# First edge stage of a graph network: groups of eight tiles in two buffers in place of groups of four in four

### What does this kernel compute?

```python
r = silu(edge_rbf @ M1); r = silu(r @ M2); r = silu(r @ M3)
tpw = (r @ M4).reshape(-1, 4, C)          # one row of 4 x 64 weights for each edge
x0, x1 = up0[snd], up1[snd]               # rows of the source nodes: 64 and 64 x 3
m0e = tpw[:, 0] * x0 * sh0 + tpw[:, 3] * einsum('ecx,ex->ec', x1, sh1) * inv3
m1e = tpw[:, 1][:, :, None] * x0[:, :, None] * sh1[:, None, :] + tpw[:, 2][:, :, None] * x1 * sh0
msg0 = segment_sum(m0e, rcv, num_segments=n)
msg1 = segment_sum(m1e, rcv, num_segments=n)
```

### What does the change do?

The stage walks the tiles in 52 groups of eight. Records and rows have two buffers of eight tiles, in place of four buffers of four; the other buffers double in size, and the PSUM sums take two sets of four banks in place of two sets of two. Every VectorE instruction other than the additions of sums now covers eight tiles. The eight additions of a group stand between them in runs of one, three, two and two; each waits for the one before it.

```diff
+WT = 2 * GT
+WG = SLOTS // WT
...
+class Wide:
+
+    def __init__(self, it, c):
+        self.g = it * 2 + c
+        self.slot = self.two = c % 2
+        self.use = it + (c // 2 + 1)
...
-        w = [tb(f"rec{s}", [L, GT, RW]) for s in range(UNROLL)]
-        x = [tb(f"x{s}", [L, GT, D]) for s in range(UNROLL)]
-        prod = [tb(f"prod{s}", [L, GT, 3, C]) for s in range(2)]
...
-        pss = [loc.enter_context(nc.psum_tensor(f"e1_pss{s}", [128, 2, 512], F32)) for s in range(2)]
+        w = [tb(f"rec{s}", [L, WT, RW]) for s in range(2)]
+        x = [tb(f"x{s}", [L, WT, D]) for s in range(2)]
+        prod = [tb(f"prod{s}", [L, WT, 3, C]) for s in range(2)]
...
+        pss = [loc.enter_context(nc.psum_tensor(f"e1_pss{s}", [128, 4, 512], F32)) for s in range(2)]
...
-                with sp.Fori(0, G // UNROLL) as it:
-                    for c in range(UNROLL):
-                        e = Turn(it, c)
+                with sp.Fori(0, WG // 2) as it:
+                    for c in range(2):
+                        e = Wide(it, c)
                         sp.wait_ge(w_free, 1)
                         sp.sem_inc(w_free, -1)
-                        sp.dma_start(w[e.slot][:, :, :], rows[:, bass.ds(e.g * GT, GT), :]).then_inc(w_in[e.slot], 16)
+                        sp.dma_start(w[e.slot][:, :, :], rows[:, bass.ds(e.g * WT, WT), :]).then_inc(w_in[e.slot], 16)
...
-                pool.sem_inc(x_free, UNROLL)
+                pool.sem_inc(x_free, 2)
...
                         pool.wait_ge(w_in[e.slot], 16)
                         pool.sem_inc(w_in[e.slot], -16)
                         idx = w[e.slot][:, :, :].bitcast(I32)
-                        for j in range(GT):
+                        for j in range(WT):
                             pool.indirect_dma_start(x[e.slot][:, j, :], None, S.table1,
                                                     bass.IndirectOffsetOnAxis(idx[:, j, D:D + 1], 0)).then_inc(x_in[e.slot], 16)
...
-                pe.sem_inc(w_free, UNROLL)
+                pe.sem_inc(w_free, 2)
                 pe.sem_inc(prod_free, 2)
...
-                    for j in range(GT):
+                    for j in range(WT):
                         to = pss[s][0:P, j // 2, (j % 2) * D:(j % 2 + 1) * D]
...
+                def added(b, bucket, j):
+                    add_sum(nc, S.agg, pss, b, j, bucket[j]).then_inc(s_acc, 1)
...
                     if sums:
                         bucket = tile_buckets(nc, S, b)
-                        add_sum(nc, S.agg, pss, b, 0, bucket[0]).then_inc(s_acc, 1)
-                    TT(same[e.two][:, :, :], bc(S.lanes[:, :], GT, 1), bc(ww[:, :, D + 4], P, 2), ALU.is_equal)
-                    nc.vector.tensor_copy(S.take[:, bass.ds(e.g * GT, GT)].unsqueeze(2), ww[:, :, :].bitcast(I32)[:, :, D:D + 1])
+                        added(b, bucket, 0)
+                    TT(same[e.two][:, :, :], bc(S.lanes[:, :], WT, 1), bc(ww[:, :, D + 4], P, 2), ALU.is_equal)
+                    nc.vector.tensor_copy(S.take[:, bass.ds(e.g * WT, WT)].unsqueeze(2), ww[:, :, :].bitcast(I32)[:, :, D:D + 1])
                     if sums:
                         done(s_acc)
-                        add_sum(nc, S.agg, pss, b, 1, bucket[1]).then_inc(s_acc, 1)
+                        added(b, bucket, 1)
+                        done(s_acc)
+                        added(b, bucket, 2)
+                        done(s_acc)
+                        added(b, bucket, 3)
...
                     if sums:
                         done(s_acc)
-                        add_sum(nc, S.agg, pss, b, 2, bucket[2]).then_inc(s_acc, 1)
+                        added(b, bucket, 4)
+                        done(s_acc)
+                        added(b, bucket, 5)
...
                     if sums:
                         done(s_acc)
-                        add_sum(nc, S.agg, pss, b, 3, bucket[3]).then_inc(s_acc, 1)
+                        added(b, bucket, 6)
+                        done(s_acc)
+                        added(b, bucket, 7)
```

More of the change, by code:

```diff
@@ L758, in tile_buckets @@
 def tile_buckets(nc, S, e):
-    _, values = nc.values_load_multi_w_load_instructions(S.bucket[0:1, bass.ds(e.g * GT, GT)], engines=DVE_ONLY, min_val=0, max_val=NT - 1,
+    _, values = nc.values_load_multi_w_load_instructions(S.bucket[0:1, bass.ds(e.g * WT, WT)], engines=DVE_ONLY, min_val=0, max_val=NT - 1,
                                                             skip_runtime_bounds_check_because="the tile table is clamped to NT - 1 where it is made")
@@ L777, in sem @@
             return S.signals.get("e1", n)
-        w = [tb(f"rec{s}", [L, GT, RW]) for s in range(UNROLL)]
-        x = [tb(f"x{s}", [L, GT, D]) for s in range(UNROLL)]
-        prod = [tb(f"prod{s}", [L, GT, 3, C]) for s in range(2)]
[L781 to L784, removed]
-        pss = [loc.enter_context(nc.psum_tensor(f"e1_pss{s}", [128, 2, 512], F32)) for s in range(2)]
-        w_in, x_in = [sem(f"record_in{s}") for s in range(UNROLL)], [sem(f"gathered{s}") for s in range(UNROLL)]
+        w = [tb(f"rec{s}", [L, WT, RW]) for s in range(2)]
+        x = [tb(f"x{s}", [L, WT, D]) for s in range(2)]
+        prod = [tb(f"prod{s}", [L, WT, 3, C]) for s in range(2)]
+        same = [tb(f"same{s}", [L, WT, P]) for s in range(2)]
+        ma = [tb(f"msg_a{s}", [L, WT, C + D]) for s in range(2)]
+        mb = [tb(f"msg_b{s}", [L, WT, D]) for s in range(2)]
+        q = tb("q", [L, WT, C])
+        pss = [loc.enter_context(nc.psum_tensor(f"e1_pss{s}", [128, 4, 512], F32)) for s in range(2)]
+        w_in, x_in = [sem(f"record_in{s}") for s in range(2)], [sem(f"gathered{s}") for s in range(2)]
         w_free, x_free, x_ready, prod_ready, prod_free, msg_ready, sum_ready, sum_free = (sem(n) for n in (
@@ L794, in _ @@
                 rows = S.rec[0:SLOTS * L, :].rearrange("(t p) d -> p t d", p=L)
-                with sp.Fori(0, G // UNROLL) as it:
-                    for c in range(UNROLL):
-                        e = Turn(it, c)
+                with sp.Fori(0, WG // 2) as it:
+                    for c in range(2):
+                        e = Wide(it, c)
                         sp.wait_ge(w_free, 1)
                         sp.sem_inc(w_free, -1)
-                        sp.dma_start(w[e.slot][:, :, :], rows[:, bass.ds(e.g * GT, GT), :]).then_inc(w_in[e.slot], 16)
+                        sp.dma_start(w[e.slot][:, :, :], rows[:, bass.ds(e.g * WT, WT), :]).then_inc(w_in[e.slot], 16)
             @block.gpsimd
             def _(pool):
-                pool.sem_inc(x_free, UNROLL)
-                with pool.Fori(0, G // UNROLL) as it:
-                    for c in range(UNROLL):
-                        e = Turn(it, c)
+                pool.sem_inc(x_free, 2)
+                with pool.Fori(0, WG // 2) as it:
+                    for c in range(2):
+                        e = Wide(it, c)
                         pool.wait_ge(x_free, 1)
@@ L834, in sums @@
                     ins.then_inc(sum_ready, 1)
-                with pe.Fori(0, G // 2) as it:
+                with pe.Fori(0, WG // 2) as it:
                     for c in range(2):
@@ L842, in body @@
                 def body(it, c):
-                    e = Turn(it, c)
-                    act.wait_ge(x_in[e.slot], 16 * GT * e.use)
+                    e = Wide(it, c)
+                    act.wait_ge(x_in[e.slot], 16 * WT * e.use)
                     act.sem_inc(x_ready, 1)
@@ L847, in body @@
                     act.sem_inc(prod_free, -1)
-                    nc.scalar.copy(S.geo[:, bass.ds(e.g * GT, GT), :], w[e.slot][:, :, D + 4:D + 9])
-                    for j in range(GT):
+                    nc.scalar.copy(S.geo[:, bass.ds(e.g * WT, WT), :], w[e.slot][:, :, D + 4:D + 9])
+                    for j in range(WT):
                         for k in range(3):
@@ L853, in body @@
                     ins.then_inc(prod_ready, 1)
-                with act.Fori(0, G // UNROLL) as it:
-                    for c in range(UNROLL):
+                with act.Fori(0, WG // 2) as it:
+                    for c in range(2):
                         body(it, c)
@@ L865, in done @@
                     dve.sem_inc(s, -1)
+                def added(b, bucket, j):
+                    add_sum(nc, S.agg, pss, b, j, bucket[j]).then_inc(s_acc, 1)
                 def body(it, c, sums=True):
-                    e, b = Turn(it, c), Turn(it, c - 2)
+                    e, b = Wide(it, c), Wide(it, c - 2)
                     ww, xx, m, v, p = w[e.slot], x[e.slot], ma[e.two], mb[e.two], prod[e.two]
@@ L906, in _ @@
                 body(0, 1, False)
-                with dve.Fori(0, G // UNROLL - 1) as it:
-                    for c in range(2, 2 + UNROLL):
+                with dve.Fori(0, WG // 2 - 2) as it:
+                    for c in range(2, 4):
                         body(it, c)
[L910 to L913, removed]
+                body(0, WG - 2)
+                body(0, WG - 1)
+                for c in range(WG - 2, WG):
```

(3 more changed lines are left out.)

### What does the profiler show before the change?

The page is one execution under the profiler, slowest core; times in us unless marked ns, Lnnn a source line. Parts: engine busy times, 40 slices in busy tenths (PEclk is TensorE's granted clock), DMA queues, the critical chain, the costliest instruction groups (busy, mean ns, idle before and its releaser), DMA issues. The chain is left out here.

```text
span 3272.7 us, 48095 instructions
## 1 busy us (share of the span) xinstructions
PE 2490.2 (76%) x10991; PEld 1884.2 (58%) x10992; DVE 1897.6 (58%) x4954; ACT 1402.5 (43%) x4253; POOL 1491.7 (46%) x1366
## 2 busy tenths in 40 slices
PE   1787776276767773479999995599999999738994
PEld 0444332255555553467777774477777777635773
DVE  9533322399999993331222213499999999842223
ACT  0232211255555541123333331488887788612331
POOL 4677777677777760000000000566666666233042
PEclk9899987599999996679999996799999999958997
DMA  4333333466666662050000001644444444213233
GB/s 142 103 132 128 123 115 111 141 185 183 184 185 184 184 150 84 0 104 1 0 0 0 0 1 41 243 129 126 126 125 125 126 126 125 50 50 97 64 110 94
DMA packets 186058, 343.61 MB, mean 105 GB/s; under 512 B 38129, under 2 KB 131866, under 8 KB 184736
## 3 DMA queue, kind: packets, MB, share of 16 engines
q0 software_dynamic: 79408, 220.16, 22.8%
q1 hardware_dynamic: 106589, 122.75, 12.5%
HBM read 247.00 MB, written 95.69 MB: 105 GB/s over the span
## 5 line engine op out<-in xcount | busy, mean ns | idle before, releaser
L1657 POOL DMA_INDIRECT e_got<-table,e_take x416 | 484.5, 1165 | 907.9 <-DVE e_take L1786 647.6
L814 POOL DMA_INDIRECT e_x<-table,e_rec x416 | 462.8, 1112 | 154.0 <-issue 110.3
L832 PE MATMUL e_pss<-e_msg_a,e_same 128*125 128x256 f32 x832 | 281.7, 423 | 242.9 <-PEq L829 242.9
L324 POOL DMA_INDIRECT edge_records<-records,put x392 | 377.2, 962 | 131.4 <-issue 96.4
L832 PEld LDWEIGHTS e_pss<-e_msg_a,e_same 128*125 128x125 f32 x832 | 164.2, 207 | 306.5 <-issue 281.8
L1290 ACT ACTIVATE m_hid<-m_psh,m_bn 128x375 f32<-128x375 f32 x320 | 178.6, 608 | 321.9 <-ACTq L1285 321.9
L361 PE MATMUL pr_psw<-M,r 128*128 128x512 f32 x392 | 216.9, 682 | 125.7 <-PEq L358 125.7
L851 ACT ACTIVATE e_prod<-e_x,e_rec 128x64 f32<-128x64 f32 x1248 | 308.8, 333 | 0.0
L1224 DVE SCALAR_TENSOR_TENSOR x_nodes<-m_pso,m_weights,x_nodes 125x256 f32 (+1 forms) x200 | 82.0, 476 | 375.6 <-DVEq L1220 375.6
L833 PE MATMUL e_pss<-e_msg_b,e_same 128*125 128x256 f32 x832 | 272.7, 412 | 0.0
L1704 PE MATMUL e_pss<-sums,e_same 128*125 128x256 f32 x832 | 254.1, 387 | 2.5 <-PEq L1701 2.4
(11 more groups left out here) (359 smaller groups left out, 5297.7 us busy)
## 6 DMA issues: line engine op xcount, KB each, us to landing
e_rec<-edge_records SPq DMA_DIRECT2D x104, 536.0 KB, 3.9
mw<-in_fW SPq DMA_DIRECT2D x16, 512.0 KB
ro_rows<-rows_by_expert SPq DMA_DIRECT2D x64, 128.0 KB, 2.1
out_by_expert<-ro_y SPq DMA_DIRECT2D x64, 128.0 KB, 1.7
e_x<-table,e_rec POOLq DMA_INDIRECT x416
e_got<-table,e_take POOLq DMA_INDIRECT x416
rows_by_expert<-sums SPq DMA_DIRECT2D x4, 1600.0 KB, 21.9
edge_records<-records,put POOLq DMA_INDIRECT x392, 2.4
```

The source lines that it names most:

```text
L324: pool.indirect_dma_start(S.rec, bass.IndirectOffsetOnAxis(put[e.slot][:, j:j + 1], 0), rec[e.slot][:, j, :], None).then_inc(out[e.slot], 16)
L814: pool.indirect_dma_start(x[e.slot][:, j, :], None, S.table1, bass.IndirectOffsetOnAxis(idx[:, j, D:D + 1], 0)).then_inc(x_in[e.slot], 16)
L832: nc.tensor.matmul(to, same[s][:, j, :], ma[s][:, j, C:C + D], start=True, stop=False)
L1657: pool.indirect_dma_start(got[s][:, j, C:C + T2], None, S.table2, bass.IndirectOffsetOnAxis(take[s][:, j:j + 1], 0)).then_inc(got_in[s], 16)
```

### How long did it take before?

| what | value |
| --- | --- |
| time, median of 3 runs | 3274.03 us (3271.09 to 3274.27) |
| the profiled execution's own time | 3274.56 us |
| its span in the profile | 3272.7 us |
| first edge stage, from the first record load to the last addition | about 607 to 1231 us of the span |
| VectorE (DVE) busy from 900 to 1000 us | 94.09 us |
| GpSimd (POOL) busy from 900 to 1000 us | 77.44 us |
| TensorE (PE) busy from 900 to 1000 us | 70.39 us |
| ScalarE (ACT) busy from 900 to 1000 us | 52.45 us |
| DMA engines from 900 to 1000 us | busy share 0.62, 184 GB/s |

### What was expected?

The prediction took the exposed reload loop of a two-buffer record slot as the bound: 26 turns at 7.7 us more, 199 us, plus 5 and 5 for the ends, less 7, net +202, so 3476 us, range 3430 to 3530.

### Faster or slower?

Run time went up by 9.0%.

| what | before | after |
| --- | --- | --- |
| time, median | 3274.15 us | 3568.44 us |
| range | 3271.09 to 3275.4 | 3568.0 to 3568.81 |
| ratio, 95% interval | | 1.0898 (1.0885 to 1.0912) |
| the profiled execution's own time, its span | 3274.56, 3272.7 us | 3568.0, 3566.3 us |
| VectorE's first multiply of the stage | 618.9 us | 625.2 us |

The kernel is 294 us slower, and all but about 1 us of it lies in the stage that was changed: its end moved from 1231.3 to 1524.4 us, by 293.1 us. Of these, 6.3 us lie ahead of the first multiply, 273.0 us between the first multiplies of the first and the last group, and 13.8 us behind.

What follows compares the result with a forecast made beforehand.

Steps and rivals of the forecast that it cites:

- the reload would bind: First edge stage: with two slots the exposed reload makes a 30.5 us turn for sixteen tiles, against 22.84 us before.
- VectorE alone bounded the stage before: First edge stage before: VectorE bounds, a group of four starting every 5.71 us, with GpSimd close behind.
- the size of the turn: One turn of a record slot: arithmetic, load, eight gathers, wait until VectorE starts and hand-overs, summing to 30.5 us.
- all hand-overs: Hand-overs within one turn of a record slot, 0.3 us together.
- The landing: From the end of the last gather until VectorE starts on the group: 2.3 us, as at the stage's start.
- the load was an estimate: Record load of a slot: estimated at 5.6 us, from 3.9 us for half the bytes in the kernel before.
- The gathers were taken: GpSimd's eight gathers of a group at about 1.35 us each, 10.6 us to the end of the last.
- The ends: Stage start about 5 us longer for four more gathers, its end some 5 us; the last turn saves about 7 us.
- The waits between additions: VectorE's body: four additions now wait for the one before, 0.66 us from start to start, not about 0.33.
- The way to a faster kernel that the prediction named: If reload, gathers and addition waits stay hidden, merged fixed costs and idle gaps save some 42 us: 3232 us; faster 0.04.
- TensorE did not matter: TensorE in the changed stage has idle time and does not matter; no time was put on it.

### Why the time rose by 294 us, and what the prediction got wrong

**The cause.** With two record buffers the reload of a buffer stands in line with everything else that the buffer needs: the arithmetic of its group, then the load, then eight gathers, then the landing of the rows. This turn took 34.2 us for sixteen tiles where the kernel before took 23.3 us. Groups of eight with four record buffers took 3313.4 us, with two 3568.4; groups of four with four buffers took 3274, with two 3591.6. So the number of record buffers is worth 255 us at a width of eight and 317 us at a width of four. Four buffers of gathered rows beside two of records changed nothing for the better (3574.4 us). The sixteen tiles of records that are held are the same before and after; what went is the number of separate pieces that can be in different states, one being computed with, one gathered for, one loading. That it is the pieces and not the tiles held shows at equal numbers of buffers: twice the tiles in each of two took the time from 3591.6 to only 3568.4 us, and in each of four from 3274 to 3313.4 us.

**That the reload would bind: right.** The prediction wrote one turn of a record buffer as a sum of arithmetic, load, gathers and landing, 30.5 us against 24.0 for VectorE and 22.6 for GpSimd, and so called a rise of 202 us. The turn is there, link by link, and both engines idle in it: from 700 to 1190 us VectorE waited 159.7 us for rows in 29 groups, GpSimd 154.8 us for records. That VectorE alone bounded the stage before, as the prediction began, was only half true. GpSimd's pauses before its gathers from 700 to 1190 us, in the kernel before:

```profile
POOL e_x L814 <- issue: 89.9, 282, 1.1
POOL e_x L814 <- POOLq L809: 12.2, 40, 0.3
POOL e_x L814 <- POOLq L811: 11.4, 13, 1.7
```

That is 0.34 us for each of 337 gathers, and eight of them took 8 x (1.11 + 0.34) = 11.6 us, which is the mean of two groups of four, 2 x 5.82.

**The step that failed: the size of the turn.** It was put at 30.5 us and is 33.8 in one turn read from the timeline, 34.3 in the mean of 44 turns and 34.2 over the whole stage. Its terms, as predicted and as the trace of the kernel after shows them:

| term | predicted | one turn | mean of 44 turns |
| --- | --- | --- | --- |
| VectorE, first multiply to the end of the last | 11.7 us | 11.51 us | 11.5 us |
| to the issue of the load (predicted: all hand-overs) | 0.3 us | 0.49 us | 0.5 us |
| issue to the first gather out of it | 5.6 us | 6.61 us | 7.1 us |
| first gather to the end of the eighth | 10.6 us | 11.28 us | 11.8 us |
| end of the last gather to VectorE's start (landing) | 2.3 us | 3.90 us | 3.5 us |
| sum | 30.5 us | 33.79 us | 34.3 us |

Three terms were too small: the load by 1.5 us in the mean, the gathers by 1.2 and the landing by 1.2.

The landing was taken from the very start of the stage, and the load was an estimate, from a load of half the bytes in the kernel before (3.9 us). In the kernel after a record load for one buffer goes out just as the last rows of the other group are on their way. When each load was held back until those rows had landed, the landing took 2.0 us in place of 3.0 and 4.0 for the two buffers, and the load itself 5.4 us in place of 6.2. So 1.5 of the 3.5 us of the mean landing and 0.8 us of the load are the price of company; the landing had been read where no record load had just gone out. When each record load left out 128 of the 268 numbers of a record, the load fell from 6.2 to 4.6 us but the longer landing only from 4.0 to 3.5, so the bytes of the load are not the whole of that company, and what the rest is stays open.

The gathers were taken at 1.35 us a piece, though the profile before had 1.11 us and 0.37 us of idle time for each, 1.48 us; no reason was given for the difference. They took 1.19 us and a pause of some 0.30. They are longer than before because VectorE's instructions are, as the last section shows.

From the first multiply of the first group to that of the last the kernel now takes 25.5 turns of 34.21 us, 872.4 us, where it took 599.4. The prediction compared its turn with four times one group of 5.71 us, where the mean of the stage was 5.82; that erred the other way, by 0.4 us a turn. Of the 92 us by which the forecast fell short, the turn thus makes 25.5 x (3.7 - 0.4) = 84 us; the rest lies in the ends of the stage.

**The ends: somewhat too small.** The prediction put 5 us on the start and 5 us on the end of the stage. The start, up to the first multiply, grew by 6.3 us, and the part behind the last group's first multiply by 13.8 us.

**The waits between additions: priced right, but not what the width costs.** An addition of sums that directly follows another waits for it; that was put at 0.66 us from start to start, and it is 0.66 us within the body of 11.5 us. But with four record buffers, pulling the additions apart freed VectorE to start a group 10.99 us after the last, in place of 11.8, and the kernel went from 3313.4 to 3334.8 us. With four record buffers GpSimd is the bound: it goes from gather to gather with its usual pause, and 8 x (1.18 + 0.32) = 12.0 us is about the mean of 12.09 us between groups. The end of the stage moved from 1231.3 to 1268.3 us with them. Of these 37 us, 17 lie between the first multiplies of the first and the last group, where each gather got 0.07 us longer (1112 to 1181 ns, 28 us for all 416, against which its pauses shrank by 4 us), and 20 us in the start and the end, which are longer with groups of eight.

**The way to a faster kernel that the prediction named did not open.** It put 3232 us on merged instructions alone, if the reload stayed hidden. With the reload hidden by four record buffers, groups of eight took 3313.4 us, since GpSimd set the pace. The merged instructions of VectorE are indeed shorter in sum (1879.7 us busy over the kernel after against 1897.6 before).

**TensorE did not matter, as said.** Its granted clock fell from 0.93 to 0.74 between 900 and 1000 us, as it now pauses before each group, and with four record buffers it was back at 0.88. The wait before its first matmul of a group, in the kernel after from 800 to 1400 us:

```profile
PE e_pss L842 <- PEq L839: 274.3, 35, 10.7
```

The slower matmuls end inside those pauses: a group's sums were complete at least 11.7 us before VectorE began the group that adds them, and the next record load went out 0.49 us after a group's last multiply in both kernels.

### What carries over to other kernels?

Count buffers in pieces, not in bytes: with two pieces, the refill of one has only the time of the other's work to hide in, and everything from the last read of a buffer to the first use of its new content adds up in one loop. Write that loop down term by term for every buffer, compare it with the number of pieces times the busiest engine's time, and take the price of each transfer from a stretch in which the other transfers run as well. When a stage has two engines near their limit, lengthening the instructions of one can slow the other, so that a gain on one is worth nothing until the other has been looked at.

### What did the runs show of the hardware that was not expected?

A gather that starts while a VectorE instruction with both inputs in SBUF is in flight does not end before that instruction does, but about 0.82 us behind it. In the timeline of the kernel with groups of eight, four record buffers and the additions in runs:

```profile
1003.43 1.19 DVE L894 TENSOR_TENSOR e_same<-lane_numbers,e_rec 128x1000 f32<-128x1000 f32 x1
1004.30 1.14 POOL L825 DMA_INDIRECT e_x<-table,e_rec  x1 [0.30 <-issue]
...
1006.26 1.75 DVE L904 TENSOR_TENSOR e_msg_b<-e_msg_a,e_rec 128x1536 f32<-128x1536 f32 x1
1007.00 1.83 POOL L825 DMA_INDIRECT e_x<-table,e_rec  x1 [0.30 <-POOLq L822]
...
1010.12 0.41 DVE L770 TENSOR_TENSOR sums<-sums,e_pss 125x256 f32 x1
1010.39 0.95 POOL L825 DMA_INDIRECT e_x<-table,e_rec  x1 [0.30 <-issue]
```

The multiply from 1006.26 ends at 1008.01, the gather that began under it at 1008.83; the mask ends at 1004.62, its gather at 1005.44. The same holds for all 238 gathers of this stage that began with at least 0.15 us of such an instruction left, and for all 167 in the kernel before: they ended 0.82 to 0.83 us behind it. The addition at 1010.12 has one input in PSUM; the gather that begins under it takes 0.95 us, as do all 48 that began under an addition alone. An instruction of 1.75 us in place of 0.95 thus holds a gather up for longer, and that is how the wider groups made the gathers slower: 1007 ns in the mean with groups of four and two record buffers, 1112 before, 1181 and 1232 with groups of eight and four record buffers. The last two differ only in the place of the additions, and so in what part of which instruction a gather meets. Where both start at the same moment it is VectorE that waits, as in the kernel before, whose mask is shown here also at a place where no gather starts with it:

```profile
902.07 0.72 DVE L880 TENSOR_TENSOR e_same<-lane_numbers,e_rec 128x500 f32<-128x500 f32 x1
...
902.08 0.95 POOL L814 DMA_INDIRECT e_x<-table,e_rec  x1 [0.30 <-issue]
...
1214.57 0.67 DVE L880 TENSOR_TENSOR e_same<-lane_numbers,e_rec 128x500 f32<-128x500 f32 x1
```

The gather has its 0.95 us, and the mask took 0.72 us in place of 0.67. The gathers read their indices from SBUF. The Trainium skill says in SBUF — State Buffer, section "Who interferes with whom", that a VectorE instruction with two SBUF inputs contends with a GpSimd instruction that reads SBUF, and one with at most one SBUF input outside the two-port modes does not; these lines agree on both halves.
